# Two heads' score maximum on the full TensorE array in three PSUM banks, and stages that end with one plain barrier

### What is the reference?

```python
x = x + 0.5 * ffn(layernorm(x), w_router, w_gate, w_up, w_down)
x = x + attn(layernorm(x), Wq, bq, Wk, bk, Wv, bv, Wo, bo)
x = x + 0.5 * ffn(layernorm(x), w_router, w_gate, w_up, w_down)

# attn, with q, k, v of shape (8, 1024, 16, 32)
q, k = rope(x @ Wq.T + bq), rope(x @ Wk.T + bk)
v = x @ Wv.T + bv
scores = einsum('bqhd,bkhd->bhqk', q, k) / sqrt(32)
out = einsum('bhqk,bkhd->bqhd', softmax(scores, axis=-1), v)
return out.reshape(8, 1024, 512) @ Wo.T + bo
```

### Which lines change?

In attention `rough` becomes one matmul for each head and half of the keys. It reads the split q and k of `scores` (96 rows: high x high, high x low, low x high), so the copies `mq` and `mk` and their four loads go. Its results go round three banks `mx`, the scores round three banks `st` (before: four and two). VectorE reduces each bank by itself, 512 elements, into `halves`, and once in each pair `join` takes the maximum of the two halves. On TensorE the four `rough` matmuls of a tile alternate with its four `scores`, and scores run three ahead of the tile where they ran two ahead. In all stages the block ends without GpSimd's drain, VectorE clears the semaphores, and one barrier on semaphores follows.

```diff
@@ -166,12 +166,13 @@
         lo = nums[0]
         for a, b in zip(nums, nums[1:] + [None]):
             if b != a + 1:
-                self.nc.all_engine_barrier(sems_to_clear=range(lo, a + 1))
+                self.nc.vector.sem_clear(range(lo, a + 1))
                 lo = b
+        self.nc.all_engine_barrier(sem_only=True)
 
     def block(self):
         self.ctx.callback(self.clear)
-        return self.ctx.enter_context(self.nc.Block())
+        return self.ctx.enter_context(self.nc.Block(no_gpsimd_drain=True))
 
 
 def matmul3(nc, out, lhs, rhs, start, stop):
@@ -1424,7 +1425,9 @@
     HALF = L // 2
     SCALE = 1.0 / float(HD) ** 0.5
     CH = 4 * KT
+    NM = CH + 1
     NG2 = KT // 2
+    NB = 3
     DEPTH = 4
     RING = 4
 
@@ -1437,16 +1440,15 @@
         ones = sb("ones", [P, HD])
         qst = [sb(f"q{b}", [P, 2, L], F32R) for b in range(DEPTH)]
         kst = [sb(f"k{b}", [P, 2, L], F32R) for b in range(DEPTH)]
-        mq = [sb(f"mq{b}", [P, L], F32R) for b in range(DEPTH)]
-        mk = [sb(f"mk{b}", [P, HALF], F32R) for b in range(DEPTH)]
         v = [sb(f"v{b}", [P, KT, 2, HD]) for b in range(DEPTH)]
         pr = [[sb(f"p{h}_{t}", [P, L]) for t in range(RING)] for h in range(2)]
         pairsum = [S.pair(sb, f"pairsum{h}", [P, L]) for h in range(2)]
+        halves = sb("halves", [P, 2, KT, 2])
         big = S.pair(sb, "big", [P, 2, KT, HD])
         o = S.pair(sb, "o", [P, HALF])
         z = S.pair(sb, "z", [P, HALF])
-        st = S.pair(ps, "st", [P, HALF])
-        mx = ps("mx", [P, 2, 2, HALF])
+        st = [ps(f"st{n}", [P, HALF]) for n in range(NB)]
+        mx = [ps(f"mx{n}", [P, HALF]) for n in range(NB)]
         op = ps("op", [P, HALF])
         zp = ps("zp", [P, HALF])
 
@@ -1468,11 +1470,15 @@
         s_z_stored = S.pair(sem, "s_z_stored")
         block = S.block()
         N_OUT = 4
-        N_IN = 3 + 3 + 2 + 2 + 1
+        N_IN = 3 + 3 + 1
 
         def tile(h, c):
 
             return slice((2 * h + c) * HD, (2 * h + c + 1) * HD)
+
+        def prior(n):
+
+            return n - NB if n >= NB else max(m for m in range(CH) if m % NB == n) - CH
 
         def half(c):
 
@@ -1498,10 +1504,6 @@
                 for blk, part in enumerate((0, 1, 0)):
                     sp.dma_start(kst[b][blk * HD:(blk + 1) * HD, :, :].bitcast(F32),
                                  k_in[part, src[0], :].rearrange("(h d) q -> d h q", h=2)).then_inc(s_in[b], 16)
-                for c in range(2):
-                    rows = slice(2 * c * HD, 2 * (c + 1) * HD)
-                    sp.dma_start(mq[b][rows, :].bitcast(F32), q_in[0, src[0], :]).then_inc(s_in[b], 16)
-                    sp.dma_start(mk[b][rows, :].bitcast(F32), k_in[0, src[0], half(c)]).then_inc(s_in[b], 16)
                 sp.wait_ge(s_v, past(KT * (p - DEPTH + 1)))
                 sp.dma_start(v[b][:, :, :, :].rearrange("p t h c -> p t (h c)"), v_in[bass.ds(p, 1), :, :].rearrange(
                     "o (t p) c -> p (o t) c", p=P)).then_inc(s_in[b], 16)
@@ -1565,7 +1567,7 @@
                     act.wait_ge(s_v, past(KT * p + kt - RING + 1))
                     act.wait_ge(s_add, past(2 * (NG2 * p + (kt - RING) // 2) + h + 1))
                 act.wait_ge(s_st, CH * p + 4 * kt + x + 1)
-                nc.scalar.activation(pr[h][kt % RING][:, c * HALF:(c + 1) * HALF], st[c][:, :], ACT.Exp,
+                nc.scalar.activation(pr[h][kt % RING][:, half(c)], st[(4 * kt + x) % NB][:, :], ACT.Exp,
                                      scale=SCALE).then_inc(s_exp, 1)
 
             def copy_row(i, b, c):
@@ -1616,11 +1618,22 @@
             def maxima(i, b, qt):
 
                 p = DEPTH * i + b
-                dve.wait_ge(s_mx, KT * p + qt + 1)
                 if qt == 0:
-                    dve.wait_ge(s_row, past(p - 1))
-                nc.vector.tensor_reduce(out=big[b % 2][:, :, qt, 0], in_=mx[:, :, :, :].rearrange("p h c k -> p h (c k)"),
-                                        axis=AX.X, op=ALU.max).then_inc(s_max, 1)
+                    dve.wait_ge(s_max, NM * p)
+                for h in range(2):
+                    for c in range(2):
+                        n = 4 * qt + 2 * h + c
+                        dve.wait_ge(s_mx, CH * p + n + 1)
+                        nc.vector.tensor_reduce(out=halves[:, h, qt, c:c + 1], in_=mx[n % NB][:, :], axis=AX.X,
+                                                op=ALU.max).then_inc(s_max, 1)
+
+            def join(i, b):
+
+                p = DEPTH * i + b
+                dve.wait_ge(s_max, NM * (p + 1) - 1)
+                dve.wait_ge(s_row, past(p - 1))
+                nc.vector.tensor_reduce(out=big[b % 2][:, :, :, 0], in_=halves[:, :, :, :], axis=AX.X,
+                                        op=ALU.max).then_inc(s_max, 1)
 
             def copy_row(i, b):
 
@@ -1632,6 +1645,7 @@
                 if left:
                     for qt in range(FIRST, KT):
                         maxima(*ahead(i, b, 1), qt)
+                    join(*ahead(i, b, 1))
                 for qt in range(FIRST):
                     if left >= 2:
                         maxima(*ahead(i, b, 2), qt)
@@ -1640,6 +1654,7 @@
 
             for qt in range(KT):
                 maxima(0, 0, qt)
+            join(0, 0)
             copy_row(0, 0)
             for qt in range(FIRST):
                 maxima(0, 1, qt)
@@ -1650,23 +1665,20 @@
             pe.wait_ge(s_const, 16)
             pe.wait_ge(s_memset, 3 + DEPTH)
 
-            def rough(i, b, qt):
+            def rough(i, b, n):
 
                 p = DEPTH * i + b
-                if qt == 0:
+                qt, h, c = n // 4, n // 2 % 2, n % 2
+                if n == 0:
                     pe.wait_ge(s_in[b], 16 * N_IN * (i + 1))
-                pe.wait_ge(s_max, KT * p + qt)
-                for c in range(2):
-                    for h in range(2):
-                        rows = slice((2 * c + h) * HD, (2 * c + h + 1) * HD)
-                        last = nc.tensor.matmul(mx[:, h, c, :], mq[b][rows, qt * P:(qt + 1) * P], mk[b][rows, :],
-                                                start=True, stop=True)
-                last.then_inc(s_mx, 1)
+                pe.wait_ge(s_max, past(NM * p + prior(n) + (1 if n >= NB else 0)))
+                nc.tensor.matmul(mx[n % NB][:, :], qst[b][0:3 * HD, h, qt * P:(qt + 1) * P],
+                                 kst[b][0:3 * HD, h, half(c)], start=True, stop=True).then_inc(s_mx, 1)
 
             def row(i, b):
 
                 p = DEPTH * i + b
-                pe.wait_ge(s_max, KT * (p + 1))
+                pe.wait_ge(s_max, NM * (p + 1))
                 pe.wait_ge(s_zo, past(p - 1))
                 for t in range(KT // 2):
                     for h in range(2):
@@ -1679,8 +1691,8 @@
                 h, c = x // 2, x % 2
                 if kt == 0:
                     pe.wait_ge(s_rowq[h], 2 * p + c + 1)
-                pe.wait_ge(s_exp, past(CH * p + 4 * kt + x - 1))
-                nc.tensor.matmul(st[c][:, :], kst[b][:, h, kt * P:(kt + 1) * P],
+                pe.wait_ge(s_exp, past(CH * p + prior(4 * kt + x) + 1))
+                nc.tensor.matmul(st[(4 * kt + x) % NB][:, :], kst[b][:, h, kt * P:(kt + 1) * P],
                                  qst[b][:, h, c * HALF:(c + 1) * HALF], start=True, stop=True).then_inc(s_st, 1)
 
             def products(p, b, kt):
@@ -1725,24 +1737,24 @@
                         totals(p - 1, TOTALS[kt], left)
                     if kt >= KT - 2:
                         totals(p, TOTALS[kt], left)
-                    for x in (2, 3):
-                        scores(p, b, kt, x)
-                    if kt < TURN and left:
-                        rough(*nxt, FIRST + kt)
-                    if kt >= TURN and left >= 2:
-                        rough(*ahead(i, b, 2), kt - TURN)
-                    for x in (0, 1):
-                        if kt + 1 < KT:
-                            scores(p, b, kt + 1, x)
+                    for x in range(4):
+                        if x == 0:
+                            scores(p, b, kt, 3)
+                        elif kt + 1 < KT:
+                            scores(p, b, kt + 1, x - 1)
                         elif left:
-                            scores(p + 1, nxt[1], 0, x)
-
-            for qt in range(KT):
-                rough(0, 0, qt)
+                            scores(p + 1, nxt[1], 0, x - 1)
+                        if kt < TURN and left:
+                            rough(*nxt, 4 * (FIRST + kt) + x)
+                        if kt >= TURN and left >= 2:
+                            rough(*ahead(i, b, 2), 4 * (kt - TURN) + x)
+
+            for n in range(CH):
+                rough(0, 0, n)
             row(0, 0)
-            for qt in range(FIRST):
-                rough(0, 1, qt)
-            for x in range(2):
+            for n in range(4 * FIRST):
+                rough(0, 1, n)
+            for x in range(3):
                 scores(0, 0, 0, x)
```

### What did one profiled run look like?

The page is one execution under the profiler, slowest core; times in us unless marked ns, Lnnn a source line. Parts: engine busy times, 40 slices in busy tenths (PEclk is TensorE's granted clock), DMA queues, the critical chain, the costliest instruction groups (busy, mean ns, idle before and its releaser), DMA issues. The chain is left out here.

```text
span 4798.5 us, 74447 instructions
## 1 busy us (share of the span) xinstructions
PE 4382.3 (91%) x26944; PEld 2855.4 (60%) x26944; DVE 3230.0 (67%) x4432; ACT 2239.4 (47%) x3619; POOL 2409.6 (50%) x1402
## 2 busy tenths in 40 slices
PE   6779999979999599999999999999976776999998
PEld 6768998868888333333333333333325665998897
DVE  6767777756667466666666666666636886777775
ACT  4533333322222166666666666666653343333332
POOL 2333443426555366666666666666654553443442
PEclk9999999989999799999999999999997887999999
DMA  4455555535555634444444444444417553555552
GB/s 144 141 190 180 191 193 175 178 123 183 174 181 166 160 76 97 97 98 98 98 98 98 100 98 99 99 99 99 99 41 196 168 153 135 194 191 176 179 189 108
DMA packets 450030, 666.74 MB, mean 139 GB/s; under 512 B 191548, under 2 KB 192848, under 8 KB 449728
## 3 DMA queue, kind: packets, MB, share of 16 engines
q1 hardware_dynamic: 419008, 596.07, 44.5%
q0 software_dynamic: 30720, 66.62, 3.7%
HBM read 502.31 MB, written 177.80 MB: 142 GB/s over the span
## 5 line engine op out<-in xcount | busy, mean ns | idle before, releaser
L1622 DVE TENSOR_REDUCE att_big<-att_mx 128x2 f32<-128x2048 f32 x512 | 1174.2, 2293 | 665.2 <-PE att_mx L1662 665.2
L1550 POOL TENSOR_TENSOR att_pairsum<-att_p,att_p 128x1024 f32<-128x1024 f32 x512 | 1202.3, 2374 | 759.8 <-PE att_zp L1706 443.7
L1568 ACT ACTIVATE att_p<-att_st 128x512 f32<-128x512 f32 x2048 | 1112.2, 595 | 579.0 <-PE att_st L1683 487.1
L1683 PE MATMUL att_st<-att_q,att_k 128*128 128x512 f32 x2048 | 879.1, 473 | 64.9 <-ACT att_p L1568 20.4
L1683 PEld LDWEIGHTS att_st<-att_q,att_k 128*128 128x128 f32 x2048 | 343.5, 187 | 809.3 <-ACT att_p L1568 492.6
L1693 PE MATMUL att_op<-att_p,att_v 128*32 128x512 f32 x4096 | 543.3, 602 | 1.0 <-ACT att_p L1568 1.0
L892 DVE TENSOR_TENSOR e_w<-e_raw,e_w 128x2048 fp32r<-128x2048 f32 x192 | 439.0, 2286 | 41.8 <-ACT e_w L887 36.5
L911 ACT ACTIVATE e_sg<-e_gp 128x320 f32<-128x320 f32 x256 | 112.0, 438 | 730.8 <-PE e_up L181 684.9
L887 ACT ACTIVATE e_w<-e_raw 128x2048 fp32r<-128x2048 f32 x192 | 367.2, 1913 | 52.6 <-DMA e_raw<-in_w_gate 48.3
L179 PE MATMUL e_gp<-e_xT,e_w 128*128 128x320 f32 x1024 | 325.4, 318 | 0.4 <-DVE e_xT L946 0.4
L181 PE MATMUL e_gp<-e_xT,e_w 128*128 128x320 f32 x1024 | 318.3, 311 | 0.0
(11 more groups left out here) (152 smaller groups left out, 8464.9 us busy)
## 6 DMA issues: line engine op xcount, KB each, us to landing
e_raw<-in_w_gate SPq DMA_DIRECT2D x64, 1024.0 KB
e_raw<-in_w_up SPq DMA_DIRECT2D x64, 1024.0 KB
e_raw<-in_w_down SPq DMA_DIRECT2D x64, 1024.0 KB
att_q<-q SPq DMA_DIRECT2D x192, 256.0 KB, 4.2
att_k<-k SPq DMA_DIRECT2D x192, 256.0 KB, 6.3
att_mq<-q SPq DMA_DIRECT2D x128, 256.0 KB, 7.9
r_x<-in_x SPq DMA_DIRECT2D x16, 1024.0 KB
x<-r_base SPq DMA_DIRECT2D x16, 1024.0 KB, 9.4
```

What stands on the lines that cost most here:

```text
L1550: nc.gpsimd.tensor_tensor(out=pairsum[h][g % 2][:, :], in0=pr[h][2 * g % RING][:, :], in1=pr[h][(2 * g + 1) % RING][:, :], op=ALU.add).the ...
L1568: nc.scalar.activation(pr[h][kt % RING][:, c * HALF:(c + 1) * HALF], st[c][:, :], ACT.Exp, scale=SCALE).then_inc(s_exp, 1)
L1622: nc.vector.tensor_reduce(out=big[b % 2][:, :, qt, 0], in_=mx[:, :, :, :].rearrange("p h c k -> p h (c k)"), axis=AX.X, op=ALU.max).then_i ...
L1683: nc.tensor.matmul(st[c][:, :], kst[b][:, h, kt * P:(kt + 1) * P], qst[b][:, h, c * HALF:(c + 1) * HALF], start=True, stop=True).then_inc( ...
```

### What were the times without the change?

| | before |
|---|---|
| time, median of 3 runs (lowest to highest) | 4805.33 us (4804.62 to 4808.12) |
| profiled execution: its time, span of the core | 4800.56 us, 4798.5 us |
| granted TensorE clock, mean | 0.968 |
| TensorE, weight loads, VectorE, ScalarE, GpSimd busy | 91%, 60%, 67%, 47%, 50% |
| attention, first `rough` to last `totals` | 1628.6 to 3585.2 us of the span |

### Did it help?

New time over old: 0.9829, so faster.

The kernel after the change takes 4726.62 us (median of 4 runs, 4723.26 to 4728.05), the kernel before 4806.73 us on the same chip (4804.62 to 4815.04): a ratio of 0.9829, 95% interval 0.9812 to 0.9846, or 80 us less. The profiled execution has a span of 4725.6 us at a mean granted TensorE clock of 0.968, as before.

The account below looks back on a forecast made before the run. The prediction took attention to be bound by TensorE's fixed order, with scores waiting for two banks. Its terms: 4805 - 66 + 10 - 8 - 2 - 5 = 4734 us; it took 4732 us, range 4700 to 4785 us.

Parts of the forecast that it names:

- What bounded attention: TensorE's score section in attention: 2.19 us per tile, bound by the wait for two score banks, which hides the maximum's matmuls.
- The new section: TensorE's score section after the change: eight full-array matmuls, 1.87 us, plus about 0.19 us for going to column-tiled products: 2.05 us.
- The gain in attention: Attention's tiles: 0.13 us less per tile, 66 us over 512 tiles, with some 10 us set against it for row copies.
- copies of the row on VectorE: Attention, each pair of heads: copies of the row may cost 0.2 us per pair, some 10 us in all.
- VectorE: Maximum's reductions in attention: four of 512 elements at some 0.7 us, 2.8 us per tile, fitting closely in a 3.05 us tile.
- The start of attention: Start of attention, where reductions and matmuls alternate in one set of banks: gains some 8 us, fewer loads 2 us.
- The stage ends: Ends of all stages: called short already, with a gain of perhaps 5 us.

### Why was the prediction right, and where it was off?

The forecast was 4732 us (4700 to 4785 us); measured were 4726.6 us, 80 us less than before. The main causes of the gain are two. TensorE's score section in attention, about 2.19 us in each of 512 tiles, became 2.07 us, because a third score bank and an order that alternates scores and maxima took away its wait; attention is 48.6 us shorter. And the stages end without GpSimd's drain: the new ends alone gave 27.5 us. The direction and the total held, but these two parts were sized wrongly in opposite directions, attention at 56 us and the stage ends at 5 us. That the total came within 6 us of the forecast is in part luck.

**What bounded attention: right.** The prediction said that TensorE's score section of each tile (2.19 us) was bound by the wait for a score bank that the exponential still read, and that the maximum's four row-tiled matmuls were hidden in that wait. The runs show both. With the maximum on the full array but two score banks and the old order, the section stays at 2.18 us and attention at 1907.6 us (1908.4 us before). With the new order and everything else as changed, but two score banks, the section is 2.41 to 2.47 us and the kernel takes 4886.3 us, slower than before by 1.6%. So the main cause in attention is the third score bank together with the alternating order; the full-array maximum doesn't save time itself. How much of it a third bank in the old order would give wasn't run. The full-array form makes room for the alternation: in this kernel it goes round three banks where the row-tiled form used four, and it follows the scores without loss. With the maximum's matmuls on 32 rows of the array in that same order, a step costs at least 0.43 us instead of 0.233 us and the kernel takes 5847.6 us (one run).

**The new section: right in length.** Eight matmuls 0.233 us apart and 0.19 us for one change of shape were to take 2.05 us; the section takes 2.07 us. The extra isn't in one place, as the prediction had it, but 0.11 us behind the section's first matmul and 0.10 us before the products.

**The gain in attention: 66 us less 10 us was forecast, 48.6 us measured.** The section wins 0.12 us, not 0.13. And one section in eight, the one that turns to the next pair, takes 2.39 us where it took 2.25 us:

```profile
2814.57 0.40 PE L1675 MATMUL att_mx<-att_k,att_q 96*128 96x512 f32 x1
2815.00 0.19 PEld L1695 LDWEIGHTS att_st<-att_q,att_k 128*128 128x128 f32 x1 [0.48 <-issue]
2815.03 0.47 PE L1695 MATMUL att_st<-att_q,att_k 128*128 128x512 f32 x1
```

There the step is 0.46 us instead of 0.233 us, and the profile shows nothing that it waited for. The scores of the next pair begin here, with more waits ahead of them and a change of registers; which of these costs it wasn't tried. The pair takes 29.14 us (2784.61 to 2813.75) where it took 29.82 us (2804.03 to 2833.85): 0.68 us x 64 = 44 us, and the rest comes from the last pair, which has no maximum to compute: a short tile there takes 2.61 us (3494.95 to 3497.56) where it took 3.18 us. The 10 us that the prediction set aside for copies of the row on VectorE didn't come from there; the sections beside them take 2.07 us like the others.

**VectorE: right.** Four reductions of 512 were to take 0.7 us each and 2.8 us together; they take 0.684 us each and, overlapped, 2.48 us for four in a row. TensorE waits for them 16.5 us in the whole kernel.

**The start of attention: right.** From reductions and matmuls in three banks instead of one set 8 us were forecast, from fewer loads 2 us; 7.2 us and 3.6 us are measured. With the four loads put back the first of the maximum's matmuls comes 2.9 us later and the kernel takes 4729.2 us, so the 50 MB less traffic isn't a cause elsewhere.

**The stage ends: the step that failed.** The prediction called them short already and gave them 5 us, from no row. The trace of the kernel before had the idle times. The new ends alone give 27.5 us (4783.2 against 4810.7 us). After routing and experts stages, in which GpSimd starts indirect transfers, it sat idle for 7.5 and 10.4 us; without the drain for 2.2 us. With the drain put back and nothing else the kernel takes 4753.8 us, 27 us more, and the idle time is again 7.7 us after the second routing and 10.4 us after the first experts stage.

**What stays open.** The work of the second routing stage, up to its last transfer, takes 443.5 us with the new ends alone and 445.4 us with the full change, against 434.7 us in the one trace of the kernel before. The drain isn't what shortens it, as with the drain put back it takes 447.8 us. That one trace is of an execution of 4800.56 us, below all the timed ones. It can be this one execution, or the stage's timing against its transfers; no run tells them apart.

### What carries over to other kernels?

Ask of each group of matmuls whether it fills a wait or makes one: here the cheap form of the maximum, four small matmuls at once, was free because the scores waited for a bank anyway, and its four banks kept that bank away. A dearer form that frees one bank and has its neighbour's shape can then be the faster one. Here the form without the bank and the order gave nothing in attention, and form and order without the bank lost 1.6%; the bank alone wasn't tried.

Read the end of every stage, not of one: idle time from GpSimd's last transfer to the next stage's first instruction differed here by what GpSimd did in the stage. The drain cost 8.2 us after a stage with indirect transfers, and nothing after one in which GpSimd started none.

### What did the runs show of the hardware?

- A change between the full array and a 32-row shape costs 0.20 us each time (0.43 us against 0.233 us from start to start, 512 columns). The trace shows what changes with it: in the kernel that alternates the two shapes a weight load of 0.18 to 0.19 us starts together with its own matmul, after 0.25 us of idle, while in the kernel after it starts under the matmul before, 0.233 us earlier. That the load, no longer hidden, is the 0.20 us fits in size, but no run shows it. Matmuls of 96 and of 128 rows in turn, both on all columns, pay nothing: 0.233 us a step.
- A weight load of 128 columns takes 181 ns with 32 rows, 186 ns with 128 rows and 190 ns with 96 rows; one of 32 columns takes 110 ns with 128 rows. The Trainium skill says in "TensorE: Matmul & The Clock Gate", LDWEIGHTS, that the columns set that time and not the rows; the trace agrees.
- TensorE's clock can fall while the engine shows as busy all the time. In the kernel that alternates 32-row and 128-row matmuls, 800 us of attention show 800.00 us of TensorE busy and a granted clock of 0.83, a mean of stretches at 1.00 (2.4 GHz) and at 0.50 (1.2 GHz, as from 2820 to 2827.5 us); in the latter the same step takes 0.72 us. Before and behind such a fall TensorE does the same alternating steps. The kernel after has a busy TensorE too (798.12 us of the same 800 us) and a granted clock of 1.00.
- GpSimd's drain cost 5.4 to 5.6 us after a routing stage and 8.2 to 8.6 us after an experts stage, in both of which GpSimd starts indirect transfers. After qkv and attention, in which it starts none, GpSimd's idle time is the same with the drain put back (8.6 and 5.7 us) as in the kernel after (8.7 and 5.8 us).
